# The first pair's products start on the rounded weights, and the warm-ups stand in two parts

**Profiler page.** How to read it: one execution, slowest core, us unless ns; L and a number is a source line. 1 busy time by engine, 2 the same in 40 slices (tenths; PEclk the granted TensorE clock), 3 DMA queues, 4 the chain that set the end, 5 groups by cost and what they waited for, 6 DMA issues and landing times.

```text
span 207.3 us, 4820 instructions; the slowest of 8 cores (204.6 to 207.3 us)
## 1 busy us (share of the span) xinstructions
PE 196.7 (95%) x1529; PEld 190.3 (92%) x1529; DVE 158.3 (76%) x525; ACT 147.8 (71%) x325; POOL 144.3 (70%) x259
## 2 busy tenths in 40 slices
PE   8499999999999999999999999999999999999970
PEld 8499999999999988998899889999999999999960
DVE  1347457887659599996799789995688986997993
ACT  4548989999992798755973985394448896767652
POOL 5178999999999989169493940187968395475762
PEclk9969999999999999999999999999999999999995
DMA  5898997768200000000000000001000023002014
GB/s 76 260 248 254 270 213 202 198 153 257 63 25 5 0 2 3 0 0 3 2 2 3 0 0 0 5 0 30 25 0 3 0 77 105 27 26 80 0 54 152
DMA packets 10261, 14.62 MB, mean 71 GB/s; under 512 B 1398, under 2 KB 5884, under 8 KB 10236
## 3 DMA queue, kind: packets, MB, share of 16 engines
q1 hardware_dynamic: 10236, 14.31, 24.6%
HBM read 12.21 MB, written 2.10 MB: 69 GB/s over the span
## 4 chain that ended last, share of the span: by engine, by line
PE 90%; DMA 4%; DVE 3%; SPq 0%; POOLq 0%; ACT 0%; issue 0%; DVEq 0%; POOL 0%
PE bank L833 24%; PE bank L834 24%; PE bank L835 24%; DMA units_middle<-in_w 4%; PE bank L954 4%; PE bank L995 3%; PE bank L853 3%; PE bank L1014 3%; PE bank L985 2%; PE bank L1064 1%; PE bank L863 1%; DVE bank L1607 0%; PE bank L872 0%; PE bank L883 0%; DVE bank L1624 0%; DVE stats L1421 0%
## 5 line engine op out<-in xcount | busy, mean ns | idle before, releaser
L833 PE MATMUL bank<-w_hi,units_split 128*128 128x256 f32 (+1 forms) x160 | 50.9, 318 | 2.9 <-DVE w_lo L1368 2.9
L835 PE MATMUL bank<-w_hi,units_split 128*128 128x256 f32 (+1 forms) x160 | 49.4, 309 | 0.0
L834 PE MATMUL bank<-w_lo,units_split 128*128 128x256 f32 (+1 forms) x160 | 49.3, 308 | 0.0
L833 PEld LDWEIGHTS bank<-w_hi,units_split 128*128 128x128 f32 x160 | 30.8, 192 | 4.1 <-DVE w_lo L1368 3.1
L835 PEld LDWEIGHTS bank<-w_hi,units_split 128*128 128x128 f32 x160 | 30.7, 192 | 1.4
L834 PEld LDWEIGHTS bank<-w_lo,units_split 128*128 128x128 f32 x160 | 30.8, 192 | 1.0
L760 POOL TENSOR_TENSOR rstd<-variance_eps,minus_half 128x2 f32<-128x2 f32 x39 | 27.1, 694 | 3.1
L1180 ACT ACTIVATE units_middle<-units_middle,offset,rstd 128x256 f32<-128x256 f32 x48 | 26.1, 594 | 3.3 <-POOL offset L763 3.0
L1406 DVE TENSOR_TENSOR units_split<-bank,units_split 128x512 fp32r<-128x512 f32 x32 | 21.7, 684 | 6.0 <-ACT units_split L1170 5.6
L1421 DVE BATCH_NORM_STATS2 stats<-units_middle 128x6 f32<-128x256 f32 x48 | 17.4, 410 | 2.7 <-POOL units_middle L780 2.7
L833 PE MATMUL bank<-wk_hi,units_split 128*128 128x256 f32 x64 | 18.4, 288 | 0.0
(11 more groups left out here) (186 smaller groups left out, 673.4 us busy)
## 6 DMA issues: line engine op xcount, KB each, us to landing
xT_in<-in_nodes_t SPq DMA_DIRECT2D x8, 256.0 KB, 8.5
x_in<-in_nodes SPq DMA_DIRECT2D x8, 256.0 KB, 3.8
out<-y_out SPq DMA_DIRECT2D x7, 256.0 KB, 2.0
adjT_in<-in_nodes_t SPq DMA_DIRECT2D x8, 128.0 KB, 6.7
adj_in<-in_nodes_t SPq DMA_DIRECT2D x8, 128.0 KB, 8.2
masks_in<-in_nodes SPq DMA_DIRECT2D x8, 128.0 KB, 5.6
adj_c<-in_nodes_t SPq DMA_DIRECT2D x8, 128.0 KB, 2.5
units_wide<-in_w SPq DMA_DIRECT2D x2, 512.0 KB, 3.8
```

Source lines behind the costliest of these rows:

```text
L833: pe.matmul(dst, rows[0], columns[0], start=start, stop=False)
L834: pe.matmul(dst, rows[0], columns[1], start=False, stop=False)
L835: return pe.matmul(dst, rows[1], columns[0], start=False, stop=stop)
```

**Starting point.**

- time, median of 3 runs: 208.59 us (207.58 to 209.13)
- profiled execution, its own time: 209.06 us
- its span, slowest core (6): 207.3 us, clock 0.981
- shortest spans (cores 1, 2): 204.6 us, clock 0.994
- busy, core 6: TensorE 196.7 us (95%), VectorE 158.3 (76%), ScalarE 147.8 (71%), GpSimd 144.3 (70%)
- chain that ended last: TensorE 90%, DMA 4%, VectorE 3%

**Reference program.**

```python
def _L0_gnn_ref(x, adj, W):
    deg = jnp.sum(adj, axis=-1, keepdims=True)
    agg = jnp.einsum('bij,bjf->bif', adj, x) / jnp.maximum(deg, EPS)
    cat = jnp.concatenate([x, agg], axis=2)
    out = jnp.einsum('bnf,of->bno', cat, W)
    return jax.nn.relu(out)
...
x = _layernorm(x + _L0_gnn_ref(x, adj, L0_gnn_W), axis=-1)
```

**Patch.** Pair 0's `neighbors` and `self` begin when the rounded weights are there: the four products of each graph that need only them run first (graph a, then b), and the four with the weights' remainder come last. The six warm-ups behind the mixer become two and two, the second two behind a wait for `split_first_a`. `neighbors:1` goes ahead of `aggregate:0` on TensorE; on ScalarE the roundings of Wb and Wa go ahead of `copy_mixer:0`, `round_mixer:0` far behind, `copy_keys:0` ahead of `round_w1:0`; on VectorE `make_dn:0` goes behind `split_xwb:0`; on GpSimd `split_mixer:0` and `split_two:0` go later.

```diff
-KEEP_WARM = (6,)
+KEEP_WARM = (2, 2)
...
-    mixer:0@0 keep_warm:0@1 neighbors:0@1 self:0@2 aggregate:0@3 neighbors:1@4 neighbors:2@5 neighbors:3@6 aggregate:1@7 aggregate:2@0
-    self:1@1 self:2@3 self:3@2 aggregate:3@4 mixer:1@5 mixer:2@6 mixer:3@7 neighbors:4@1 neighbors:5@0 neighbors:6@3
+    mixer:0@0 keep_warm:0@1 keep_warm:1@1 neighbors:0@1 self:0@2 neighbors:1@4 aggregate:0@3 neighbors:2@5 self:1@1
+    neighbors:3@6 aggregate:1@7 aggregate:2@0 self:2@3 self:3@2 aggregate:3@4 mixer:1@5 mixer:2@6 mixer:3@7 neighbors:4@1
...
-    count_edges:0 invert_count:0 split_first_b:0 split_first_a:0 make_dn:0 split_wb:0 sum_degree:0 split_wa:0
-    invert_degree:0 split_xwb:0 count_edges:1 add_x1:0 count_edges:2 count_edges:3 count_edges:4 split_xwb:1 split_xwb:2
+    count_edges:0 invert_count:0 split_first_b:0 split_first_a:0 split_wb:0 sum_degree:0 split_wa:0 invert_degree:0
+    split_xwb:0 make_dn:0 count_edges:1 add_x1:0 count_edges:2 count_edges:3 split_xwb:1 split_xwb:2 count_edges:4
...
-    round_adjT:0 scale_inc:0 round_first_b:0 round_first_a:0 copy_mixer:0 round_mixer:0 round_wb:0 round_wa:0 round_xT:1
+    round_adjT:0 scale_inc:0 round_first_b:0 round_first_a:0 round_wb:0 round_wa:0 copy_mixer:0 round_xT:1 round_xwb:0
...
-    make_x1:1 round_adjT:7 scale_inc:7 copy_mixer:5 round_w1:0 copy_keys:0 round_x1T:1 copy_x1T:1 make_x1:2 copy_mixer:6
+    round_adjT:7 scale_inc:7 copy_mixer:5 copy_keys:0 round_w1:0 round_x1T:1 copy_x1T:1 make_x1:2 copy_mixer:6 relu_x1:4
...
-    split_adjT:3 split_adjT:4 split_wv:0 mask_adj:1 floor_degree:1 floor_degree:2 split_two:0 sum_x1:0 split_xT:4 split_xT:5
+    split_adjT:4 split_wv:0 split_mixer:0 mask_adj:1 floor_degree:1 floor_degree:2 sum_x1:0 split_xT:4 split_xT:5 split_xT:6
...
             def keep_warm(t):
 
+                if t.pair == 1:
+                    pe.wait_ge(S["split_first_a"], count("split_first_a", 0))
...
+            def first_product(bank, t, first, rounded, split):
+
+
+                pe.wait_ge(S[rounded], count(rounded, 0))
+                for b, rest in enumerate(("split_first_a", "split_first_b")):
+                    pe.wait_ge(S[rest], count(rest, 0))
+                    for c in range(FC):
+                        for n, nodes in enumerate((xT_hi, xT_lo)):
+                            pe.matmul(halves(bank)[:, b], of(nodes, t)[:, c, b], w0_hi[:, first + c, :], start=b == 0 and c == 0 and n == 0, stop=False,
+                                      skip_group_check=True)
+                pe.wait_ge(S[split], count(split, 0))
+                for b in range(PAIR):
+                    for c in range(FC):
+                        last = pe.matmul(halves(bank)[:, b], of(xT_hi, t)[:, c, b], w0_lo[:, first + c, :], start=False, stop=c == FC - 1,
+                                         skip_group_check=True)
+                return last
...
             def neighbors(t):
                 bank = take(t, "neighbors")
-                pe.wait_ge(S["split_wb"], count("split_wb", 0))
-                wait_xT(t)
-                for b in range(PAIR):
-                    if t.pair == 0 and b == 1:
-                        pe.wait_ge(S["split_first_b"], count("split_first_b", 0))
-                    last = by_weights(bank, t, b, xT_hi, xT_lo, w0_hi, w0_lo, FC)
+                if t.pair == 0:
+                    last = first_product(bank, t, FC, "round_wb", "split_wb")
+                else:
+                    pe.wait_ge(S["split_wb"], count("split_wb", 0))
+                    wait_xT(t)
+                    for b in range(PAIR):
+                        last = by_weights(bank, t, b, xT_hi, xT_lo, w0_hi, w0_lo, FC)
```

More of the change, by code:

```diff
@@ L26 @@
 PE_ORDER = """
-    mixer:0@0 keep_warm:0@1 neighbors:0@1 self:0@2 aggregate:0@3 neighbors:1@4 neighbors:2@5 neighbors:3@6 aggregate:1@7 aggregate:2@0
-    self:1@1 self:2@3 self:3@2 aggregate:3@4 mixer:1@5 mixer:2@6 mixer:3@7 neighbors:4@1 neighbors:5@0 neighbors:6@3
-    aggregate:4@5 make_g:0@6 neighbors:7@1 flip_x1:0@7 aggregate:5@0 mixer:4@3 self:4@4 self:5@2 aggregate:6@5 mixer:5@6
-    keys:0@1 flip_x1:1@7 make_scores:0@3 weigh:0@4 mixer:6@6 mixer:7@1 keys:1@3 flip_x1:2@7 self:6@4 self:7@6 weigh:1@0
@@ new lines @@
+    neighbors:3@6 aggregate:1@7 aggregate:2@0 self:2@3 self:3@2 aggregate:3@4 mixer:1@5 mixer:2@6 mixer:3@7 neighbors:4@1
+    neighbors:5@0 neighbors:6@3 aggregate:4@5 make_g:0@6 neighbors:7@1 flip_x1:0@7 aggregate:5@0 mixer:4@3 self:4@4 self:5@2
+    aggregate:6@5 mixer:5@6 keys:0@1 flip_x1:1@7 make_scores:0@3 weigh:0@4 mixer:6@6 mixer:7@1 keys:1@3 flip_x1:2@7 self:6@4
+    self:7@6 weigh:1@0 aggregate:7@2 flip_x1:3@3 keys:2@1 spread:1@5 values:0@7 keys:3@4 gather_w:1@0 weigh:2@2 flip_x1:4@5
@@ new lines @@
+    values:1@3 flip_x1:5@1 weigh:3@6 keys:4@0 make_bias:0@7 values:2@4 weigh:4@2 keys:5@5 make_mean:0@3 spread:3@1 weigh:5@0
+    values:3@7 mix:0@6 mix:1@2 spread:5@5 values:4@3 gather_w:3@0 hidden_a:0@1 hidden_b:0@6 gather_w:5@5 hidden_b:1@2
+    flip_x1:6@0 hidden_a:1@1 flip_h_b:0@4 flip_h_a:0@5 flip_x1:7@6 values:5@7 keys:6@3 keys:7@0 flip_h_b:1@1 weigh:6@2
+    flip_h_a:1@6 mix:2@7 weigh:7@3 project:0@5 hidden_b:2@4 spread:7@0 mix:3@6 hidden_a:2@7 project:1@2 gather_w:7@3
+    convolve:0@1 hidden_b:3@5 hidden_a:3@0 flip_h_b:2@6 mix:4@7 mix:5@4 flip_h_a:2@1 values:6@3 flip_h_b:3@2 values:7@0
@@ L40 @@
+    convolve:1@5 project:2@6 flip_x3:0@7 flip_h_a:3@3 hidden_a:4@4 hop_two_a:0@1 hidden_a:5@0 mix:6@5 hidden_b:4@2
+    hidden_b:5@6 flip_x3:1@7 hidden_b:6@3 flip_h_a:4@4 flip_h_b:4@0 flip_h_b:5@5 hidden_a:6@2 hop_two_a:1@6 mix:7@7
+    convolve:2@4 flip_h_a:5@0 hop_two_b:0@2 hidden_a:7@5 hop_two_b:1@3 flip_h_a:6@7 flip_h_b:6@4 hidden_b:7@0 project:3@5
     spread_scores:0@7 flip_h_b:7@4 project:4@0 flip_h_a:7@7 spread_scores:1@1 project:5@2 convolve:3@3 convolve:4@6
@@ L90 @@
-    round_g:0 scale_agg:4 copy_x1T:0 round_xwb:7 round_adjT:6 round_x1T:0 copy_mixer:4 relu_x1:3 scale_inc:5 scale_inc:6
-    make_x1:1 round_adjT:7 scale_inc:7 copy_mixer:5 round_w1:0 copy_keys:0 round_x1T:1 copy_x1T:1 make_x1:2 copy_mixer:6
-    relu_x1:4 scale_agg:5 copy_mixer:7 copy_keys:1 copy_x1T:2 round_x1T:2 scale_agg:6 relu_x1:5 make_x1:3 relu_x1:6
-    round_wk:0 copy_x1T:3 round_x1T:3 scale_agg:7 exp_w:1 copy_keys:2 make_x1:4 prob_w:1 relu_x1:7 copy_w:1 make_x1:5
-    copy_keys:3 round_x1T:4 copy_x1T:4 round_mixer:4 round_bias:0 round_x1T:5 copy_x1T:5 copy_keys:4 copy_keys:5 make_x2:0
@@ L95 @@
-    make_x2:1 exp_w:3 round_zT:0 prob_w:3 round_zT:1 exp_w:5 double_x2:0 double_x2:1 round_w2:0 prob_w:5 copy_w:3 make_x1:6
-    copy_w:5 make_x1:7 relu_hidden:0 copy_x1T:6 round_x1T:6 round_h_b:0 round_h_a:0 copy_x1T:7 round_x1T:7 relu_hidden:1
-    make_x2:2 copy_keys:6 round_h_b:1 copy_keys:7 round_h_a:1 double_x2:2 round_zT:2 make_x2:3 double_x2:3 round_projected:0
+    round_adjT:0 scale_inc:0 round_first_b:0 round_first_a:0 round_wb:0 round_wa:0 copy_mixer:0 round_xT:1 round_xwb:0
+    round_xT:2 round_xT:3 scale_agg:0 round_adjT:1 round_adjT:2 round_xwb:1 round_adjT:3 round_xwb:2 round_adjT:4 relu_x1:0
@@ new lines @@
+    round_wv:0 round_mixer:0 scale_inc:1 scale_inc:2 scale_inc:3 round_two:0 round_xwb:3 scale_agg:1 round_xT:4 scale_agg:2
+    round_xT:5 round_xT:6 scale_inc:4 copy_mixer:1 round_mixer:1 copy_mixer:2 round_mixer:2 round_xwb:4 round_xT:7
+    copy_mixer:3 round_xwb:5 round_mixer:3 make_x1:0 round_xwb:6 round_adjT:5 relu_x1:1 relu_x1:2 scale_agg:3 round_g:0
+    scale_agg:4 copy_x1T:0 round_xwb:7 round_adjT:6 round_x1T:0 copy_mixer:4 relu_x1:3 scale_inc:5 scale_inc:6 make_x1:1
+    round_adjT:7 scale_inc:7 copy_mixer:5 copy_keys:0 round_w1:0 round_x1T:1 copy_x1T:1 make_x1:2 copy_mixer:6 relu_x1:4
@@ new lines @@
+    scale_agg:5 copy_mixer:7 copy_keys:1 copy_x1T:2 round_x1T:2 scale_agg:6 relu_x1:5 make_x1:3 relu_x1:6 round_wk:0
+    copy_x1T:3 round_x1T:3 scale_agg:7 exp_w:1 copy_keys:2 make_x1:4 prob_w:1 relu_x1:7 copy_w:1 make_x1:5 copy_keys:3
+    round_x1T:4 copy_x1T:4 round_mixer:4 round_bias:0 round_x1T:5 copy_x1T:5 copy_keys:4 copy_keys:5 make_x2:0 make_x2:1
+    exp_w:3 round_zT:0 prob_w:3 round_zT:1 exp_w:5 double_x2:0 double_x2:1 round_w2:0 prob_w:5 copy_w:3 make_x1:6 copy_w:5
+    make_x1:7 relu_hidden:0 copy_x1T:6 round_x1T:6 round_h_b:0 round_h_a:0 copy_x1T:7 round_x1T:7 relu_hidden:1 make_x2:2
@@ L98 @@
+    copy_keys:6 round_h_b:1 copy_keys:7 round_h_a:1 double_x2:2 round_zT:2 make_x2:3 double_x2:3 round_projected:0
     round_zT:3 exp_w:7 prob_w:7 relu_hidden:2 make_x2:4 make_x2:5 double_x2:4 double_x2:5 round_mixer:5 copy_w:7
@@ L112 @@
 POOL_ORDER = """
-    split_adjT:0 split_mixer:0 floor_degree:0 split_xT:1 split_xT:2 mask_adj:0 split_xT:3 split_adjT:1 split_adjT:2
-    split_adjT:3 split_adjT:4 split_wv:0 mask_adj:1 floor_degree:1 floor_degree:2 split_two:0 sum_x1:0 split_xT:4 split_xT:5
-    split_xT:6 floor_degree:3 root_x1:0 floor_degree:4 split_xT:7 split_mixer:1 split_mixer:2 split_adjT:5 sum_x1:1
```

(27 more changed lines are left out.)

**After the run.** New time over old: 1.0049, so close to no change.

The changed kernel took 209.44 us (median of 22 runs) beside 208.56 us for the kernel before (22 runs on the same chips). The ratio is 1.0049, with a 95% interval of 1.003 to 1.0067: slower by about 1.0 us. (Some executions of either kernel are disturbed, on one die, and take over 225 us; the ratios here leave those out.)

A forecast was written before the change was run, and what follows sets the result against it. TensorE was taken as critical, so only the start could give time: 0.7 us from earlier products plus 1.4 us from the clock, 2.1 us, taken as 2.0, giving 206.6 us, range 205.3 to 208.3.

The forecast's parts named there:

- The 2 us that the start was to give: Start of the kernel, slowest core: 0.7 us from earlier first products plus 1.4 us from the clock, 2.1, taken as 2.0.
- First products earlier by VectorE's 0.7 us: TensorE, pair 0: eight of twelve products run on the rounded weight alone, never waiting for its remainder; about 0.7 us off.
- The clock kept, 1.4 us on the slowest core: TensorE on core 6, 12.0 to 15.2 us: full instead of half clock, 28 matmuls instead of 16, gives 1.4 us.
- Idle stretches shorter than 2.1 us would keep the clock: TensorE at the start: core 6 would idle 1.1 and about 1.5 us, neither as long as the 2.1 behind falls.
- `neighbors:1` ahead of `aggregate:0` counts nothing: TensorE, early pairs: the swap moves equal work; its input split is ready near 12.8 us, about when preceding products end.
- The moves of copy_keys:0 and split_two:0 lie off the chain: Queues of ScalarE and GpSimd: moving these two tasks was taken to lie off the chain of waits, with no time counted.

**Why the prediction was wrong.**

The forecast was 206.6 us with a range of 205.3 to 208.3; measured were 209.44 us beside 208.56 us before, slower by 0.5%. Two steps failed. The 2 us that the start was to give did not come, and moves on GpSimd that were counted as nothing cost about 1 us. Point by point:

- **First products earlier by VectorE's 0.7 us: right at the start, but not kept.** They began 0.99 us earlier in the mean of the cores (9.12 to 8.13 us), and the weights' remainder was never waited for. By 24 us nothing of it was left: on the five cores that had kept their clock in the kernel before, GpSimd's `split_xT:4` (the remainder of pair 4's nodes) began 0.1 us later in the mean.
- **The clock kept, 1.4 us on the slowest core: the larger term of the sum, and the one that failed as to the measured time.** In the profiled executions it was right: no core fell at the start, where three had before, and these three were 1.4 to 1.6 us earlier at 24 us. But the sum took the slowest core of one profiled execution for the usual one. In 45 other executions of the kernel before, a mean clock like that core's 0.981 (0.982 or less) stands on 20 of 360 cores, and the 26 executions without such a core were faster in the median by only 0.2 us on one chip and 1.0 us on another. Nor did the change end it: 8 of its 160 cores show 0.982 to 0.984. With TensorE's part of the change alone (products on the rounded weights, warm-ups two and two), the kernel took 1.0004 times the time before (0.9984 to 1.0024) instead of 2.0 us less. There a core whose nodes came late idled 2.68 us ahead of the second warm-ups, which wait for the nodes, ran at half the clock, and ended at 207.1 us.
- **Idle stretches shorter than 2.1 us would keep the clock: not borne out.** In the changed kernel with the mixer's remainder (`split_mixer:0`) moved later on GpSimd, cores fell to 0.50 behind waits of 1.96 and 1.78 us; with TensorE's old order put back, a core idled 2.20 us and kept 1.00.
- **`neighbors:1` ahead of `aggregate:0` counts nothing: wrong by 0.7 us early on.** Its input was taken to be ready when the products before it end, as worked out on core 6. There it held. On the seven cores whose weights came earlier TensorE waited 0.2 to 1.3 us for pair 1's node remainder. With TensorE's old order put back, five cores waited 0.4 to 1.2 us for another split in its place and the time was not separable (1.0022), so the order as such isn't the loss: the products ahead were done earlier than their followers' inputs.
- **"The moves of copy_keys:0 and split_two:0 lie off the chain": the second step that failed.** The chain of waits of the kernel before ran through TensorE, and the prediction took a task of another engine to be free because it wasn't on that chain. GpSimd was right behind it. On core 0 TensorE reached `keys:1` at 44.04 us, and the split that it needs there ended at 43.78, only 0.26 us earlier. For `copy_keys:0` the step held: with that swap on ScalarE undone the kernel was not faster (1.008).

The main cause of the slowdown is the move of GpSimd's remainder of the 128x512 weight of the last layer (`split_two:0`, 1.2 us) from ahead of `split_xT:4` to behind it. Ahead of it GpSimd must wait for ScalarE's rounding anyway, so the task had been nearly free; behind it GpSimd runs without a wait up to the norm of pair 1 (`root_x1:1`). That way grew from 13.28 to 14.45 us on core 0 and by 1.08 us in the mean, and TensorE got a wait of 0.56 us before `keys:1`. The sum, in means of eight cores: GpSimd reaches `split_xT:4` 0.50 us earlier (23.99 to 23.49), all of it from the three cores whose clock no longer fell, needs 1.08 us more behind it, and so is 0.58 us later at `root_x1:1` (37.38 to 37.96); the spans are 0.4 us longer. Moving that task alone, in the kernel before, took 1.0089 times the time (1.0055 to 1.0123). There part of the loss was a clock that fell on many cores; the cores that kept theirs were 0.8 us longer.

What stays open: no run put `split_two:0` alone back in the changed kernel. With it and the mixer's remainder both moved to later places the wait before `keys:1` (0.56 us on most cores) went from all cores, but another, up to 0.8 us, came at 50 us where the work then stood, and the kernel still took 1.0036 times the time before (1.0001 to 1.007). So the runs show that the move costs time and how, not how much of the 1.0 us it is. The moves of `make_dn:0` on VectorE and of `round_mixer:0` on ScalarE have no run of their own. Nor is it shown where the 8 of 160 cores lost their clock, which ended at 207.9 to 208.4 us; the executions with such a core took 209.7 to 210.2 us. In the kernel with the mixer's remainder moved, whose TensorE order is the same, two cores fell at 10.6 and 13.9 us and ended at 208.2 and 207.8 us.

The Trainium skill, "Perfetto Trace Analysis", section "Optimization Strategy", says that a kernel may have several regimes, in which the most-contended engine changes over time. The trace agrees in part: GpSimd is busy for 70% of the span, fewer than any other engine, yet on core 0 it has 27.33 us of work in the 28.70 us from 15.3 to 44, as much as ScalarE (27.34); TensorE stays the busiest there too (28.51). The Trainium skill, "GPSIMD Engine Reference", section 3.1, has a two-input operation of 2048 elements take 1.96 times as long on GpSimd as on VectorE. Here a node remainder of 128x512 takes 1.29 us on GpSimd and a weight's of that size 0.69 us on VectorE, 1.87 times (the remainder that was moved took 1.20), so a task moved on that queue is dear.

**What to carry to other kernels.**

A task in a fixed queue is free where the engine waits anyway, and paid in full on the far side of that wait; before moving it, look for the next wait of its own engine, not for its share of the whole span. The chain that ended last shows one way, so ask of each join on it how much later the second input would have to come to end last: here it was 0.26 us. And a gain on the slowest core helps only if the reason for its lateness goes for every core; late weights and late nodes are two reasons. Before pricing a clock that fell in one profiled execution, count in how many executions and on how many cores it falls: here it was 3 of 8 cores in the profile and 20 of 360 in others.

**What the runs showed of the hardware.**

TensorE's clock fell to its lower level (1.2 GHz, a granted 0.50) behind a wait of only 0.65 us at 43 to 45 us, on four of eight cores in two kernels: the kernel before with `split_two:0` moved alone, and the changed kernel with the swap on ScalarE undone. It did not fall on any core in the profiled execution of the change, where the wait was 0.56 us and stood a few products later, before `keys:1`. Ahead of the wait with the fall TensorE had run the twelve products of `keys:0`, four transposes and twelve products of 2 columns (`make_scores`). At the start it fell behind idle times of 1.78, 1.96, 2.08, 2.10, 2.12 and 2.89 us and in one of 2.68 us, but kept its clock through 1.61 us on core 6 of the changed kernel and through 2.20 us on a core of the changed kernel with TensorE's old order; there a core also kept it through 2.58 us at 27 us. So the length of an idle gap alone did not tell whether the clock would fall; a fall at 44 us lengthened the way from `keys:0` to the seventh product of `keys:1` by 1.0 to 1.6 us.
